# One warm-up product removed, and the second products of A moved behind chunk 5

## Chip, cores, metric

The kernel runs on the 8 cores of one Trainium2 chip. Each core works on its own eighth of the batch and no core talks to another. The metric is the device time in microseconds of the slowest core, over one execution.

## What is computed

64 sequences of 64 tokens with 256 features pass through three feed-forward networks (256 to 1024 to 256, relu between): one chosen by the sequence's label out of five, and two shared ones. A small gate network reads the three outputs of each sequence's first token and gives three weights; the result is the input plus the weighted sum.

```
def _dense(x, wi_, wo_):
    return jax.nn.relu(x @ wi_) @ wo_
s0 = _dense(x, swi[0], swo[0])
s1 = _dense(x, swi[1], swo[1])
wi_sel = wi[type_label]
wo_sel = wo[type_label]
h = jax.nn.relu(jnp.einsum('bsd,bdf->bsf', x, wi_sel))
eo = jnp.einsum('bsf,bfd->bsd', h, wo_sel)
gate_in = jnp.concatenate([eo[:, 0], s0[:, 0], s1[:, 0]], axis=-1)
w = jax.nn.softmax(jax.nn.relu(gate_in @ g1) @ g2, axis=-1)
w = w[:, :, None, None]
return eo * w[:, 0] + s0 * w[:, 1] + s1 * w[:, 2]
```

The function's result is added to x.

## The kernel before

A core has 8 sequences, 512 tokens. In the program the first shared network is called A, the second B, and the labelled ones are done in four units of 128 tokens: TWINS1, DUO1, DUO2 and TWINS2. A duo unit is two sequences of one label, a twins unit two sequences whose labels may differ, each with its own weights. Which sequence goes to which place is worked out on the chip from the labels.

**Precision.** A and B, and the second products of the duos, use fp32r operands split in two: a high part that ScalarE makes by a copy (`upper`, L570, for weights; the relu, L540, for hidden values) and a low part that VectorE makes as the difference (`lower`, L678; `low`, L661). A product is then three matmuls: high by high, low by high, high by low. What is not split runs as plain fp32, which is recorded as two MATMULs each.

**Chunks.** The 1024 hidden features are eight chunks of 128. For chunk f of A, the first product (`hidden_A(f)`, matmuls on L311) is six matmuls of 512 columns into the PSUM bank `hid[f % 4]`; ScalarE takes the relu, VectorE the low part, and the bank is then free for the chunk four further on (`hid_free`). The second product (`project_A(f)`, matmuls on L330) is twelve matmuls of 256 columns that add chunk f's share to the output banks. It needs the high and the low part of the half of swo_in in which chunk f lies (`w_lo_done`), and chunk f's low hidden part.

**The start.** Chunks 0 and 1 of A are computed in plain fp32 straight from the loaded data, with no split (L439, eight records): each waits for one half of x and one piece of swi_in. Ahead of them stands the warm-up (L432): one plain fp32 product (two records) of a tile of ones, which GpSimd fills by a memset, into bank 3, which nobody reads. It exists to keep TensorE active before the data is there.

**What sets the order.** Each engine runs an order written out by hand, in one block per engine, and all meet by semaphores. On TensorE the start reads: warm-up, chunks 0 and 1, hidden_A 2, 3, 4, project_A(0), hidden_A 5, 6, project_A(1), hidden_A 7, and then the first products of TWINS1 (`hidden_twins`, L400), project_A 2 and 3, and so on. ScalarE: the two halves of x, three pieces of swi_in, relu 0 and 1, the first half of swo_in, relu 2, 3, 4, the second half of swo_in, relu 5, then (after a wait on the placing table and two register loads) the copy of the TWINS1 tokens into `xs_raw` (L607), relu 6 and 7. VectorE: the choice of weights from the labels, the low parts of x and of swi_in, low parts 0 and 1, the low part of swo_in's first half, low parts 2, 3, 4, the placing table (`rank_batches`, `fill_places`, which ends with L750), low part 5, the second half of swo_in, low parts 6 and 7.

`hidden_twins(TWINS1, 0)` waits for its bank, for `xs_raw` and for the two first-layer weights that GpSimd's indirect DMAs gather (`gathered`). The DMA queue of SyncE issues x, swi_in and swo_in's two halves one after the other at the start; GpSimd issues the gathers as soon as the rows are named, and they share the bandwidth with swo_in.

Of the kernel before, what the change touches and what calls it, by code (L numbers as in the profile page):

```python
# [14 lines left out]
P = 128  # L15
# [24 lines left out]
GROUP = 32  # L40
GROUPS = P // GROUP
HIDS = 4
WARMUP = 1
FOUR = FC // 2


# [10 lines left out]
def splits_to(q):  # L57
    return sum(is_split(i) for i in range(q + 1))
# [37 lines left out]
def build(nc):  # L96
# [14 lines left out]
    with ctx:  # L111
        def sb(name, shape, dt=F32):
            return ctx.enter_context(nc.sbuf_tensor(name, shape, dt))

        def bank(name):
            return ctx.enter_context(nc.psum_tensor(name, [P, 512], F32))

        def sem(name):
            return ctx.enter_context(nc.semaphore(name))
# [26 lines left out]
        ones = sb("ones", [P, P])  # L146
# [15 lines left out]
        hid = [bank(f"hid{i}") for i in range(HIDS)]  # L162
# [19 lines left out]
        ones_done, warmed = sem("ones_done"), sem("warmed")  # L182
# [116 lines left out]
        def _(pe):  # L299
# [6 lines left out]
            def hidden_split(q, w_at, hi, lo, x0, n):  # L306
                hid_free(q)
                for c in range(DC):
                    o = w_at + c * P
                    for i, (w, x) in enumerate(((hi, x_hi), (hi, x_lo), (lo, x_hi))):  # L310
                        mm = pe.matmul(hid[q % HIDS][:, 0:n], w[:, o:o + P], x[:, c, x0:x0 + n],  # L311
                                       start=(c == 0 and i == 0), stop=(c == DC - 1 and i == 2))
                mm.then_inc(hid_full, 1)

            def hidden_A(f):
                pe.wait_ge(x_lo_done, DC)
                pe.wait_ge(w_lo_done, A_WI + f // 2)
                hidden_split(f, f * DC * P, *home[0], 0, TOK)
# [6 lines left out]
            def project_A(f):  # L325
                pe.wait_ge(w_lo_done, A_WO + 1 + f // FOUR)
                pe.wait_ge(h_lo_done, splits_to(f))
                for k in range(BLOCKS):
                    for i, (h, w) in enumerate(((h_hi, home[1][0]), (h_lo, home[1][0]), (h_hi, home[1][1]))):
                        mm = pe.matmul(A_to[k], h[:, f, k * P:(k + 1) * P], w[:, f * D:(f + 1) * D],  # L330
                                       start=(f == 0 and i == 0 and k % 2 == 0), stop=(f == FC - 1 and i == 2), skip_group_check=True)
                mm.then_inc(a_used, 1)
# [94 lines left out]
                                       skip_group_check=True)  # L427
                mm.then_inc(unit_done, 1)

            pe.wait_ge(ones_done, 1)  # L430
            for _ in range(WARMUP):
                pe.matmul(hid[HIDS - 1][:, :], ones[:, :], ones[:, 0:1].to_broadcast([P, 512]), start=True, stop=True)  # L432

            for c in range(DC):
                pe.wait_ge(x_loaded[c], 16)
# [7 lines left out]
            hidden_A(2)  # L443
            hidden_A(3)
            hidden_A(4)
            project_A(0)
            hidden_A(5)
            hidden_A(6)
            project_A(1)
            hidden_A(7)  # L450
# [85 lines left out]
        def _(act):  # L536
# [31 lines left out]
            def upper(k):  # L568
                src, hi, _, a, b = PIECES[k]
                act.activation(hi[:, a:b], src[:, a:b], ACT.Copy).then_inc(w_hi_done, 1)  # L570
# [310 lines left out]
```

## Time and profile before

| | us |
|---|---|
| three runs | 92.19, 101.13, 102.02 (median 101.13) |
| the profiled execution | 92.89 |
| its span, slowest core (3) | 90.8 |
| spans of the eight cores | 89.6 to 90.8 |
| TensorE busy on core 3 | 83.0 (91%) |
| VectorE, ScalarE, GpSimd busy | 39.9, 34.5, 20.0 |

Times in the trace are counted from the first instruction of the core. In its rows PE is TensorE, DVE VectorE, ACT ScalarE, POOL GpSimd, and SPq SyncE's DMA queue. Durations of matmuls overlap: where one follows the other without a wait, the distance of two starts is what a matmul costs, and the duration given is longer. A number in square brackets is idle time ahead of the instruction, and behind the arrow stands what ended it ("issue" where the profile shows nothing that did).

### The profile page before, as it was taken

Reading aid. Unit: us, or ns where it says so; the run is one execution under the profiler, and the core shown is the slowest. Engines: PE = TensorE matmul, PEld = TensorE weight load, DVE = VectorE, ACT = ScalarE, POOL = GpSimd, SP = SyncE. Lnnn points to the kernel's source line nnn. Section 1 sums busy time; section 2 is a strip of 40 time slices with the busy share of each in tenths; the row PEclk is TensorE's granted clock in tenths of the full one; section 3 lists DMA queues with packets and bytes.
Section 4 is the critical chain, followed back from the end, with each engine's and each line's share of the span. In section 5 each row is a group of like instructions: output and inputs, shape, how many; then the busy total and the mean of one; then the engine's idle time right before and its main releaser. Section 6 shows DMA issues by size and latency. Waiting matters only on the chain.

```text
span 90.8 us, 1378 instructions; the slowest of 8 cores (89.6 to 90.8 us)
## 1 busy us (share of the span) xinstructions
PE 83.0 (91%) x536; PEld 64.5 (71%) x536; DVE 39.9 (44%) x77; ACT 34.5 (38%) x57; POOL 20.0 (22%) x27
## 2 busy tenths in 40 slices
PE   5499991999999999999999999999999999999930
PEld 2134680989339999867999349866688899689930
DVE  0289645985700001830348305358444352108940
ACT  4423819425340404831283254977243420020000
POOL 1005887307674000004803200400400000000000
PEclk9999999999999999999999999999999999999998
DMA  1969999999999989999999949998012400000053
GB/s 45 285 142 310 312 349 334 332 343 350 357 318 354 318 332 365 332 321 339 332 347 318 338 179 188 283 323 311 9 58 78 153 0 0 7 0 0 0 166 65
DMA packets 5462, 20.40 MB, mean 225 GB/s; under 512 B 976, under 2 KB 2384, under 8 KB 3664
## 3 DMA queue, kind: packets, MB, share of 16 engines
q0 software_dynamic: 1920, 13.11, 42.0%
q1 hardware_dynamic: 3120, 6.89, 26.0%
q10 hardware_dynamic: 416, 0.32, 1.1%
q8 instruction: 4, 0.07, 0.3%
q14 instruction: 2, 0.02, 0.0%
HBM read 19.27 MB, written 1.05 MB: 224 GB/s over the span
## 4 chain that ended last, share of the span: by engine, by line
PE 78%; DMA 10%; SPq 3%; DVE 2%; ACT 1%; issue 1%
PE hid L311 17%; PE out_bank L330 13%; DMA raw<-swo_in 10%; PE hid L365 8%; PE job_bank L425 8%; PE hid L400 8%; PE out_bank L349 7%; PE job_bank L380 7%; PE job_bank L349 6%; SPq L218 2%; PE hid L412 2%; DVE home_lo L678 1%; ACT home_hi L570 1%; PE job_bank L496 1%; SPq L221 1%
## 5 line engine op out<-in xcount | busy, mean ns | idle before, releaser
L678 DVE TENSOR_TENSOR home_lo<-raw,home_hi 128x1024 fp32r<-128x1024 f32 (+1 forms) x13 | 14.1, 1100 | 9.2 <-ACT home_hi L570 9.1
L661 DVE SCALAR_TENSOR_TENSOR h_lo<-hid,h_hi 128x512 fp32r<-128x512 f32 x18 | 12.1, 688 | 11.2 <-ACT h_hi L540 11.2
L540 ACT ACTIVATE h_hi<-hid 128x512 fp32r<-128x512 f32 x18 | 10.4, 596 | 11.9 <-PE hid L311 9.2
L570 ACT ACTIVATE home_hi<-raw 128x1024 fp32r<-128x1024 f32 (+1 forms) x13 | 12.1, 956 | 3.7 <-DMA raw<-swo_in 2.0
L311 PE MATMUL hid<-x_hi,home_hi 128*128 128x512 f32 x28 | 11.7, 417 | 0.0
L330 PE MATMUL out_bank<-home_hi,h_hi 128*128 128x256 f32 x32 | 9.4, 294 | 1.8 <-DVE home_lo L678 1.8
L311 PE MATMUL hid<-x_lo,home_hi 128*128 128x512 f32 x28 | 11.0, 392 | 0.0
L311 PE MATMUL hid<-x_hi,home_lo 128*128 128x512 f32 x28 | 10.9, 390 | 0.0
L330 PE MATMUL out_bank<-home_hi,h_lo 128*128 128x256 f32 x32 | 9.0, 282 | 0.0
L330 PE MATMUL out_bank<-home_lo,h_hi 128*128 128x256 f32 x32 | 9.0, 282 | 0.0
L258 POOL DMA_INDIRECT raw<-wo_in,row_of x6 | 5.6, 941 | 14.9 <-PE job_bank L425 13.5
L661 DVE SCALAR_TENSOR_TENSOR duo_lo<-hid,duo_hi 128x512 fp32r<-128x512 f32 x2 | 1.4, 692 | 16.0 <-ACT duo_hi L540 16.0
L258 POOL DMA_INDIRECT raw<-wi_in,row_of x6 | 6.6, 1102 | 7.9 <-DVE row_of L729 6.5
L330 PEld LDWEIGHTS out_bank<-home_hi,h_hi 128*128 128x128 f32 x32 | 6.1, 190 | 3.1 <-DVE home_lo L678 2.2
L296 POOL DMA_INDIRECT e_rows<-unit_out,row_to x4 | 4.3, 1068 | 17.3 <-ACT unit_out L576 17.0
L365 PE MATMUL hid<-xs_raw,raw 128*128 128x128 f32 x64 | 7.7, 276 | 0.0
L365 PEld LDWEIGHTS hid<-xs_raw,raw 128*128 128x128 f32 x64 | 7.4, 192 | 0.4 <-issue 0.4
L425 PE MATMUL job_bank<-raw,h_plain 128*64 128x256 f32 x64 | 7.3, 382 | 0.0
L400 PE MATMUL hid<-raw,xs_raw 128*64 128x512 f32 x32 | 7.3, 598 | 0.0
L439 PE MATMUL hid<-x_raw,raw 128*128 128x512 f32 x8 | 5.7, 875 | 1.2 <-DMA raw<-swi_in 1.2
L311 PEld LDWEIGHTS hid<-x_hi,home_hi 128*128 128x128 f32 x28 | 5.3, 189 | 1.4 <-issue 0.6
L425 PEld LDWEIGHTS job_bank<-raw,h_plain 128*64 128x64 f32 x64 | 4.4, 137 | 2.5 <-issue 0.4
(103 smaller groups left out, 137.4 us busy)
## 6 DMA issues: line engine op xcount, KB each, us to landing
raw<-swo_in SPq DMA_DIRECT2D x2, 512.0 KB, 9.8
raw<-swi_in SPq DMA_DIRECT2D x1, 1024.0 KB, 9.6
raw<-swo_in SPq DMA_DIRECT2D x1, 1024.0 KB, 7.6
raw<-swi_in SPq DMA_DIRECT2D x3, 256.0 KB, 5.9
g_sb<-g_in SPq DMA_DIRECT2D x1, 768.0 KB, 9.0
x_raw<-x_in SPq DMA_DIRECT2D x2, 256.0 KB, 3.8
xs_raw<-xt_in SPq DMA_DIRECT2D x1, 512.0 KB, 11.3
e_out<-e_rows SPq DMA_DIRECT2D x1, 512.0 KB, 4.3
```

Source lines behind the costliest of these rows:

```text
L258: pool.indirect_dma_start(raw_job[j][i][:, :], None, w, bass.IndirectOffsetOnAxis(row_of[:, j:j + 1], 0)).then_inc(gathered[j][i], 16)
L311: mm = pe.matmul(hid[q % HIDS][:, 0:n], w[:, o:o + P], x[:, c, x0:x0 + n], start=(c == 0 and i == 0), stop=(c == DC - 1 and i == 2))
L330: mm = pe.matmul(A_to[k], h[:, f, k * P:(k + 1) * P], w[:, f * D:(f + 1) * D], start=(f == 0 and i == 0 and k % 2 == 0), stop=(f == FC - 1 ...
L349: mm = pe.matmul(B_to[k], h[:, f, k * P:(k + 1) * P], w[:, f * D:(f + 1) * D], start=(f == 0 and i == 0), stop=(f == FC - 1 and i == 2))
L365: mm = pe.matmul(hid[q % HIDS][:, g * PT:(g + 1) * PT], raw_job[j][0][:, o:o + P], xs_raw[:, c, x0:x0 + PT], start=(g == 0 and c == 0), st ...
L380: mm = pe.matmul(unit_bank(u)[:, 0:D], h[:, f, 0:PT], w[:, f * D:(f + 1) * D], start=(f == 0 and i == 0), stop=(f == FC - 1 and i == 2))
L400: mm = pe.matmul(to[i * S:(i + 1) * S], xs_raw[:, c, x0:x0 + S], w[:, half, c], start=(c == 0), stop=(c == DC - 1), skip_group_check=True)
L425: mm = pe.matmul(unit_bank(u)[i * S:(i + 1) * S, 0:D], h_plain[:, f, i * S:(i + 1) * S], raw_job[j][1][:, f * D:(f + 1) * D], start=(f == ...
L540: act.activation(to, frm, how).then_inc(hid_taken, 1)
L570: act.activation(hi[:, a:b], src[:, a:b], ACT.Copy).then_inc(w_hi_done, 1)
L661: dve.scalar_tensor_tensor(out=to, in0=frm, scalar=0.0, in1=upper_part.bitcast(F32), op0=ALU.max, op1=ALU.subtract).then_inc(h_lo_done, 1)
L678: dve.tensor_tensor(lo[:, a:b], src[:, a:b], hi[:, a:b].bitcast(F32), ALU.subtract).then_inc(w_lo_done, 1)
```

## The change

Two edits, both in TensorE's order. The warm-up product and TensorE's wait for the tile of ones go; the tile itself and its memset stay, since ScalarE reads it. `project_A(0)` is issued behind `hidden_A(5)` in place of ahead of it. No other engine's order is touched.

```diff
@@ -40,7 +40,6 @@
 GROUP = 32
 GROUPS = P // GROUP
 HIDS = 4
-WARMUP = 1
 FOUR = FC // 2
@@ -427,9 +426,6 @@
                                        skip_group_check=True)
                 mm.then_inc(unit_done, 1)
 
-            pe.wait_ge(ones_done, 1)
-            for _ in range(WARMUP):
-                pe.matmul(hid[HIDS - 1][:, :], ones[:, :], ones[:, 0:1].to_broadcast([P, 512]), start=True, stop=True)
 
             for c in range(DC):
                 pe.wait_ge(x_loaded[c], 16)
@@ -443,8 +439,8 @@
             hidden_A(2)
             hidden_A(3)
             hidden_A(4)
+            hidden_A(5)
             project_A(0)
-            hidden_A(5)
             hidden_A(6)
             project_A(1)
             hidden_A(7)
```

## Rows read from the trace of the kernel before

**Rows 1.** The page: TensorE's busy time, and the 40 slices of 2.27 us.
```profile
PE 83.0 (91%) x536; PEld 64.5 (71%) x536; DVE 39.9 (44%) x77; ACT 34.5 (38%) x57; POOL 20.0 (22%) x27
...
PE   5499991999999999999999999999999999999930
...
GB/s 45 285 142 310 312 349 334 332 343 350 357 318 354 318 332 365 332 321 339 332 347 318 338 179 188 283 323 311 9 58 78 153 0 0 7 0 0 0 166 65
```

**Rows 2.** The chain that ended last, in order of time: start, us, what.
```profile
4.00 9.47 DMA raw<-swo_in
...
14.59 1.24 DVE home_lo L678
...
17.56 2.75 PE hid L311 x12
20.30 1.43 PE out_bank L330 x12
...
81.26 5.86 PE job_bank L349 x48
```

**Rows 3.** Timeline of core 3, TensorE: start, us, line, what [idle before].
```profile
1.00 2.07 PE L432 MATMUL hid<-ones 128*128 128x512 f32 x2 [1.00 <-POOL ones L254]
4.27 5.68 PE L439 MATMUL hid<-x_raw,raw 128*128 128x512 f32 x8 [1.20 <-DMA raw<-swi_in]
...
13.65 0.39 PE L311 MATMUL hid<-x_hi,home_lo 128*128 128x512 f32 x1
15.87 0.38 PE L330 MATMUL out_bank<-home_hi,h_hi 128*128 128x256 f32 x1 [1.82 <-DVE home_lo L678]
...
23.05 3.65 PE L400 MATMUL hid<-raw,xs_raw 128*64 128x512 f32 x16
```

**Rows 4.** The list of cores: span and granted clock.
```profile
core 2: 90.4 us, clock 0.994
core 3: 90.8 us, clock 0.997
...
core 5: 90.4 us, clock 1.000
```

**Rows 5.** TensorE's timelines of cores 1, 5 and 2: the first second-layer product.
```profile
14.92 0.39 PE L330 MATMUL out_bank<-home_hi,h_hi 128*128 128x256 f32 x1 [0.22 <-DVE home_lo L678]
...
15.58 0.38 PE L330 MATMUL out_bank<-home_hi,h_hi 128*128 128x256 f32 x1 [0.78 <-issue]
...
15.54 0.28 PE L330 MATMUL out_bank<-home_hi,h_hi 128*128 128x256 f32 x1
```

**Rows 6.** Timeline of core 3, VectorE.
```profile
11.18 1.28 DVE L661 SCALAR_TENSOR_TENSOR h_lo<-hid,h_hi 128x512 fp32r<-128x512 f32 x2
...
15.73 1.88 DVE L661 SCALAR_TENSOR_TENSOR h_lo<-hid,h_hi 128x512 fp32r<-128x512 f32 x3
...
19.86 0.17 DVE L750 CAST batch_of<-batch_f 128x8 int32<-128x8 f32 x1
```

**Rows 7.** Timeline of core 3, ScalarE.
```profile
21.47 0.82 ACT L607 ACTIVATE xs_raw<-x_raw 128x128 f32 x2 [1.89 <-issue]
```

**Rows 8.** Timeline of core 3, TensorE, four narrow stretches: single opening records.
```profile
6.96 1.06 PE L439 MATMUL hid<-x_raw,raw 128*128 128x512 f32 x1
...
7.81 0.85 PE L439 MATMUL hid<-x_raw,raw 128*128 128x512 f32 x1
...
8.50 0.59 PE L439 MATMUL hid<-x_raw,raw 128*128 128x512 f32 x1
...
8.93 0.59 PE L439 MATMUL hid<-x_raw,raw 128*128 128x512 f32 x1
```

**Rows 9.** TensorE's timelines of cores 2 and 4: the opening products.
```profile
4.79 6.82 PE L439 MATMUL hid<-x_raw,raw 128*128 128x512 f32 x8 [1.72 <-DMA raw<-swi_in]
...
5.38 5.90 PE L439 MATMUL hid<-x_raw,raw 128*128 128x512 f32 x8 [2.31 <-DMA raw<-swi_in]
```

## The prediction, made before the changed kernel was run

> **What bounds the kernel now.** I read the page first. TensorE is busy 83.0 of 90.8 us; its line over the slices is full from the third slice almost to the end, except for a 1 in the seventh (13.6 to 15.9 us) [rows 1]. So the end is set by TensorE, and only what shortens or lengthens its own line of work moves the time. The chain of waits agrees: it begins with a transfer of swo_in that lands at 13.47, passes through ScalarE and then VectorE's low part of that weight (14.59 to 15.82), and from 15.87 to the last product it is TensorE alone [rows 2]. After that only VectorE's last term and the output's transfer follow. There is one hole in TensorE on the slowest core: chunk 4's last first-layer product starts at 13.65, and the first second-layer product waits until 15.87 for home_lo [rows 3].
>
> The list of cores comes next, because the time is that of the slowest. Core 3 has 90.8 us (90.75 by its last instruction), cores 2 and 5 90.4 (core 2 90.39), the other five less [rows 4]. The hole is no common one: on cores 1 and 5 the same product waits 0.22 and 0.78 us, and core 6 lies between them; on core 2 it follows the last chunk-4 product without a wait, and cores 0, 4 and 7 look like core 2 [rows 5]. Why they differ is seen in the opening products (below): the core whose clock rises late is still computing when the weight arrives.
>
> The profiled execution took 92.89 us, so 2.1 us lie around its 90.8 us span. The three plain runs were 92.19, 101.13 and 102.02 us. The profile belongs to the level of the first. Nothing in the trace shows the 9 us that the median of the three has more, so my sum is made on 92.89 us, and the upper level enters the range only.
>
> **Part 1: chunk 5 ahead of the second products.** One chunk is six products; twelve take 2.75 us in the chain [rows 2], so 1.375 us. Core 3 after the change: chunk 4 is issued by 13.65 + 0.23 = 13.88, chunk 5 by 15.25, and home_lo is still the last to come, so project_A(0) starts at 15.87 as before. The 1.375 us of chunk 5 are gone from behind it. What chunk 5 needs is there: its bank was emptied by VectorE at 11.18 + 1.28 = 12.46 [rows 6], and its weights are those of chunk 4's piece. Chunks 6 and 7 need banks 2 and 3, emptied by the first two of the three low parts that run from 15.73 to 17.61, so by about 16.4 and 17.0, against new starts at 17.4 and 20.2: neither waits. The twins need bank 0, free at 17.61.
>
> What is late next is the twins' product, which stood at 23.05 [rows 3]. Without a new wait it would start at 23.05 - 1.375 = 21.68. But it reads xs_raw, which ScalarE finishes at 21.47 + 0.82 = 22.29 [rows 7]. That copy hangs on the placing table, which VectorE ends at 19.86 + 0.17 = 20.03 [rows 6], followed by register loads on ScalarE; none of it is moved. VectorE runs the placing steps behind chunk 4, whose time is set by swo_in. Add 0.05 us, as from home_lo's end at 15.82 to the product at 15.87, and the twins start at 22.34. Core 3 gains **0.71 us**, not 1.375, and waits 0.66 us at a new place. Queued behind that wait is all that TensorE has left; nothing passes it. In ScalarE's line chunk 5's relu comes earlier, but the copy behind it waits for the placing table all the same. The twins' gathered weights are no limit: the GB/s line sums to 4.8 MB by 18.2 us [rows 1], about what x, the A weights, the small tables (2.75 MB) and the first two gathers (2.1 MB) need.
>
> Core 5 would gain about 1.0 us by its hole (a product at 14.64 in place of 15.58, and a dearer first one), and its copy, 0.29 us earlier than core 3's, holds it to 0.7. Cores 1 and 6 gain 0.5 and 0.6, since their holes are shorter than chunk 5. On cores 0, 2, 4 and 7 two pieces of work of a full engine change places: gain 0, cost 0, since the number of switches between the two kinds of product is the same. Between bounds of 0 and 1.375 us for one core the row nearest to it decides: for core 3 that of the copy.
>
> New spans: core 3 90.05, core 5 89.7, core 2 still 90.4. So the slowest is now a core that had no hole, and the kernel gains 90.75 - 90.39 = **0.36 us**. Everything behind moves forward by at most 0.7 us. The stretches from 25 to 87 us have no wait on a transfer in the chain, so I take it as handed through.
>
> **Part 2: no warm-up product.** It is two records, from 1.00 to 3.07 us. The real products start at 4.27, released by swi_in's transfer [rows 3], so no time of the engine is freed: it now idles the whole 4.27 us. The price is that of the clock. Of the eight opening records on core 3 the one at 6.96 us lasts 1.06 us and the next starts 0.85 us later; those at 8.50 and 8.93 last 0.59 us and lie 0.43 apart [rows 8]. That is the 1.2 and the 2.4 GHz level, and the step falls into the fifth record, at about 8.3 us, 4 us after the products began. The eight last 5.68 us on core 3, 5.90 on core 4 and 6.82 on core 2 [rows 3, 9]. Each microsecond of delay of the rise costs half a microsecond, so the 1.14 us between cores 3 and 2 mean a rise 2.3 us later. The warm-up is the same 2.07 us on all of them. It did not save any core from at least 4 us at the low level. I therefore take **0** for its removal. The bounds: if the warm-up counted from its own start, removal would delay the rise by 4.27 - 1.00 = 3.27 us and cost 1.64; in the other direction the engine waits for swi_in either way, so nothing is freed, and only a rise that comes up to 2.3 us earlier on a core like core 2, as core 3's did, would give it up to 1.1 us.
>
> The Trainium skill speaks against this edit: by its page "TensorE: Matmul & The Clock Gate" (Part 1: The HAM clock gate) the array's clock is halved by default and activity releases it, so a product ahead of the real ones ought to help. It says too that the point of the change moves from run to run, with which the spread over the cores agrees. By the first rule the cost is the 1.64 us above, by the second none can be seen.
>
> **Sum.** 92.89 - 0.36 - 0 = **92.5 us**. Its own range is 91.7 to 93.3.
>
> **The rivals.**
> - A, chance 0.20: the warm-up did bring the rise forward. For it: the core with the short pause after it, core 3 (1.20 us), has 5.68 us, and core 2 with 1.72 us has 6.82 [rows 3, 9]. Against it: core 4 has the longest pause, 2.31 us, and 5.90 us [rows 9]. The place is the opening products and chunks 2 and 3, and the price falls whole on cores without a hole: core 2's 90.4 + 1.64 = 92.0, so 94.2 us in all. It turns slower than before once the rise is more than 0.7 us later (half of that eats the 0.36 us), and slower by over 2% (94.75 us) only from 4.4 us.
> - B, chance 0.20: no difference. Which core is slowest depends on when transfers land and the clock rises; if before's other runs were bound by a core without a hole, as core 2 nearly was, part 1 gives nothing: 92.9 us.
> - C, chance 0.06: the copy for the twins is ready earlier than I think, or core 2 was an accident, and chunk 5's whole time shows: 92.89 - 1.375 = 91.5 us.
> - My forecast has 0.50; 0.04 is left for other causes.
>
> **How the numbers follow.** 92.5 us is the likeliest. Forecast, B and C lie in 91.5 to 93.3, A reaches 94.2. The median of three runs may again fall on the upper level, as two of the three did; a change at the start moves that level as little, to 100.7 to 102.2 us. To hold 8 in 10 the range must reach there: 91.5 to 102.2. A measurement of this kernel can tell about 2% from no change. Between like runs: faster by over 2% would need 91.0 us or less, which is more than C gives and so needs a cause that I don't see, 0.05; slower by over 2% needs A at more than its bound, or an unseen cost, 0.08; within 2%, 0.87.
>
> **What would show it.** On a core with a late swo_in: six more first-layer products ahead of project_A(0), that product's wait down from 1.8 to about 0.4 to 0.7 us, and a new wait of some 0.6 us ahead of the first twins product, released by ScalarE's xs_raw. On cores with a late clock: neither wait. The opening eight products between 5.6 and 7.1 us as before; if all eight cores lie at 6.9 to 7.0 with slow records in chunk 2, part 2 is wrong and A holds. If project_A(0) never waits on any core and the slowest span is below 89.6, C holds.

## The result, and the profile after

| | before | changed |
|---|---|---|
| median of the runs, us | 96.8 (92.19 to 102.02, 4 runs) | 101.52 (101.34 to 101.85, 4 runs; a fifth execution took 102.79) |
| profiled execution, us | 92.89 | 101.34 |
| ratio, changed to before | | 1.1011, 95% interval 1.0899 to 1.1123 |
| spans of cores, us | 89.6 to 90.8 | 89.0 to 90.0, and 98.9 and 99.2 on cores 0 and 1 |

The changed kernel is slower: by 10% in the ratio, and by 5% in the medians, because before's executions are themselves a mixture of some at 92 and some at 101 to 102 us. Its 101.52 us lies in the stated range, which reached to 102.2 us, but the forecast was 92.5 us; the range reached so far only to cover the level on which two of before's three runs had lain, not because the mechanism forecast leads there. The ratio sets executions of the changed kernel in which some cores have a granted clock of 0.84 against the executions of before that have none, since the changed kernel had no other kind.

The list of cores of the changed kernel (core, span, mean granted clock of TensorE):

```profile
core 0: 98.9 us, clock 0.840
core 1: 99.2 us, clock 0.840
core 2: 89.8 us, clock 0.994
core 3: 89.8 us, clock 0.996
...
core 6: 89.0 us, clock 1.000
```

Against [rows 4] two things stand here at once. Six cores are a little faster than in before (89.0 to 90.0 against 89.6 to 90.8), as the move was to bring about. Two neighbours are 9 us longer, at a lower clock. The page of core 1 shows where that begins: PEclk is the granted clock in tenths over 40 slices of 2.48 us, and it turns to 8 in the seventh slice and stays.

```profile
PE   0199999999999999999999999999999999999980
...
PEclk9999998888888888888888888888888888888888
```

The PE line has no hole as in [rows 1]; core 1 had hardly one before (0.22 us [rows 5]). It is no wait that costs the time now: TensorE is full and does less. The same stretches of core 1 and core 3 (us, busy time and count by engine, PEclk, DMA share, GB/s):

```profile
15.00:25.00 10.00, 10.00 (x52) 7.18 (x53) 7.05 (x21) 3.87 (x8) 5.24 (x9) 0.81 1.00 341
60.00:80.00 20.00, 20.00 (x107) 15.82 (x107) 9.04 (x11) 8.77 (x14) 1.93 (x2) 0.81 0.22 71
...
15.00:25.00 10.00, 10.00 (x57) 7.13 (x58) 7.29 (x21) 4.51 (x8) 6.03 (x10) 1.00 0.98 332
60.00:80.00 20.00, 19.89 (x139) 16.07 (x135) 8.04 (x11) 6.80 (x12) 0.96 (x1) 1.00 0.17 57
```

The first two lines are core 1, the last two core 3. From 60 to 80 us core 1 does 107 matmuls, core 3 139 (not the same ones, since core 1 is behind by then, so the counts give the direction only). The granted clock is 0.81 on the one and 1.00 on the other. The step can be seen in the timeline of core 1, and core 3's follows for comparison:

```profile
4.53 5.60 PE L435 MATMUL hid<-x_raw,raw 128*128 128x512 f32 x8 [4.53 <-DMA raw<-swi_in]
...
14.08 0.39 PE L310 MATMUL hid<-x_hi,home_lo 128*128 128x512 f32 x1
14.31 0.39 PE L310 MATMUL hid<-x_hi,home_hi 128*128 128x512 f32 x1
14.54 0.41 PE L310 MATMUL hid<-x_lo,home_hi 128*128 128x512 f32 x1
...
15.04 0.43 PE L310 MATMUL hid<-x_hi,home_hi 128*128 128x512 f32 x1
15.31 0.43 PE L310 MATMUL hid<-x_lo,home_hi 128*128 128x512 f32 x1
...
15.83 0.30 PE L329 MATMUL out_bank<-home_hi,h_hi 128*128 128x256 f32 x1
...
4.38 6.71 PE L435 MATMUL hid<-x_raw,raw 128*128 128x512 f32 x8 [4.38 <-DMA raw<-swi_in]
...
16.18 0.39 PE L310 MATMUL hid<-x_hi,home_lo 128*128 128x512 f32 x1
16.40 0.28 PE L329 MATMUL out_bank<-home_hi,h_hi 128*128 128x256 f32 x1
...
22.14 2.37 PE L399 MATMUL hid<-raw,xs_raw 128*64 128x512 f32 x10
```

At 14.54 us, with the second product of chunk 5, a product of core 1 grows from 0.39 to 0.41 and then 0.43 us, and the starts lie 0.27 apart in place of 0.23. project_A(0) starts without a wait on both cores, as on all eight. The opening products last 5.60 and 6.71 us, no longer than with the warm-up [rows 3, 9].

### The profile page after: what moved, and what is told of

It reads as the page before. It is cut to its first block, busy times and chain, and to the rows that moved or that the text cites. A ratio compares the mean times of both kernels' runs of the same rounds, so it can differ in the third digit from the quotient of the medians.

```text
span 99.2 us, 1374 instructions; the slowest of 8 cores (89.0 to 99.2 us)
## 1 busy us (share of the span) xinstructions
PE 91.7 (92%) x534; PEld 72.2 (73%) x534; DVE 39.9 (40%) x77; ACT 34.6 (35%) x57; POOL 19.3 (19%) x27
## 4 chain that ended last, share of the span: by engine, by line
PE 92%; DMA 3%; DVE 0%; SPq 0%; issue 0%
PE hid L310 22%; PE out_bank L329 13%; PE hid L364 9%; PE job_bank L424 9%; PE hid L399 9%; PE out_bank L348 7%; PE job_bank L379 7%; PE job_bank L348 7%; PE hid L435 6%; DMA raw<-swi_in 3%; PE hid L411 2%; PE job_bank L492 1%; PE hid L509 1%; PE hid L481 1%; DVE twin_h L815 0%; PE hid L500 0%
## 5 line engine op out<-in xcount | busy, mean ns | idle before, releaser
L310 PE MATMUL hid<-x_lo,home_hi 128*128 128x512 f32 x28 | 11.9, 423 | 0.0
L310 PE MATMUL hid<-x_hi,home_lo 128*128 128x512 f32 x28 | 11.9, 423 | 0.0
L329 PE MATMUL out_bank<-home_hi,h_lo 128*128 128x256 f32 x32 | 9.7, 304 | 0.0
L329 PE MATMUL out_bank<-home_lo,h_hi 128*128 128x256 f32 x32 | 9.7, 304 | 0.0
L364 PE MATMUL hid<-xs_raw,raw 128*128 128x128 f32 x64 | 9.2, 309 | 0.0
L364 PEld LDWEIGHTS hid<-xs_raw,raw 128*128 128x128 f32 x64 | 8.8, 223 | 0.5 <-issue 0.5
L424 PE MATMUL job_bank<-raw,h_plain 128*64 128x256 f32 x64 | 8.9, 440 | 0.0
L399 PE MATMUL hid<-raw,xs_raw 128*64 128x512 f32 x32 | 8.9, 705 | 0.0
L329 PEld LDWEIGHTS out_bank<-home_hi,h_hi 128*128 128x128 f32 x32 | 7.0, 220 | 1.1 <-issue 1.0
L310 PEld LDWEIGHTS hid<-x_hi,home_hi 128*128 128x128 f32 x28 | 5.9, 211 | 2.1 <-issue 1.3
```

Of the source, the lines that this page charges most:

```text
L364: mm = pe.matmul(hid[q % HIDS][:, g * PT:(g + 1) * PT], raw_job[j][0][:, o:o + P], xs_raw[:, c, x0:x0 + PT], start=(g == 0 and c == 0), st ...
L399: mm = pe.matmul(to[i * S:(i + 1) * S], xs_raw[:, c, x0:x0 + S], w[:, half, c], start=(c == 0), stop=(c == DC - 1), skip_group_check=True)
L424: mm = pe.matmul(unit_bank(u)[i * S:(i + 1) * S, 0:D], h_plain[:, f, i * S:(i + 1) * S], raw_job[j][1][:, f * D:(f + 1) * D], start=(f == ...
```

## The experiments

Each kernel was run beside the kernel before on the same chip, in lots of several kernels, one chip to a lot. What had to be counted is how often a pair of neighbouring cores (0 and 1, 2 and 3, 4 and 5, 6 and 7) has a low granted clock (a mean under 0.97, mostly 0.84), so each execution gives four pairs. Neighbours go together: over all counted executions, one of a pair was low without the other in 2 of 1088 pairs. How many executions a kernel got was not the same for all, so medians of the whole mix are a coarse measure. "Like against like" is the ratio of the executions without a low pair to before's executions without one.

| kernel | low pairs | executions with none | those, median us | before, same lots: low pairs; executions with none |
|---|---|---|---|---|
| changed (all three lots; before beside the last two) | 42 of 68 | 0 of 17 | | 31 of 112; 8 of 28 |
| no warm-up, old order | 28 of 56 | 0 of 14 | | 31 of 112; 8 of 28 |
| move alone, one warm-up | 23 of 56 | 0 of 14 | | 31 of 112; 8 of 28 |
| move, two warm-ups | 17 of 120 | 16 of 30 | 91.7 | 62 of 224; 14 of 56 |
| old order, two warm-ups | 11 of 104 | 16 of 26 | 92.1 | 43 of 204; 19 of 51 |
| move, three warm-ups | 15 of 24 | 0 of 6 | | 12 of 92; 13 of 23 |
| changed, pause at 16 us | 18 of 24 | 0 of 6 | | 12 of 92; 13 of 23 |
| changed, x zero | 0 of 48 | 12 of 12 | 91.85 | 12 of 92; 13 of 23 |
| move, two warm-ups of zeros | 11 of 32 | 1 of 8 | 91.9 | 31 of 112; 6 of 28 |
| changed, pause ahead of chunk 4 | 10 of 52 | 6 of 13 | 92.4 | 31 of 112; 6 of 28 |
| move, one warm-up, that pause | 0 of 48 | 12 of 12 | 92.6 | 0 of 92; 23 of 23 |
| move, two warm-ups, that pause | 4 of 48 | 9 of 12 | 92.4 | 0 of 92; 23 of 23 |

In the last two lots of the changed kernel before's median is 101.8 and 101.9 us, as that of the changed kernel: what the change takes away is the executions at 92 us, none in 12 there (none in 17 in all) where before had 8 of 28. The mean over the executions of these two lots is 101.8 against 99.3 us, 2.5% more.

### First: the change again, and its halves

The changed kernel as it is:

> The changed kernel once more, beside the kernel before. Its five runs were 101.3 to 102.8 us, with two or more neighbouring cores at a granted clock of 0.84 and spans near 99, all other cores at 89.0 to 90.0; four runs of before were 92.19, 92.47, 101.13 and 102.02. Theory T (the change itself brings the lower granted clock about): at least four of five rounds again at 101 to 103 us while before has some at 92. Theory N (it is chance, the same for both kernels): a mixture of some 92 and some 101, as before has. In both, cores at a clock of 0.99 or more keep spans of 89.0 to 90.0.

Six executions, 101.52 to 102.10 us (median 101.8), 16 of 24 pairs low. Before had 18 of 68 on the same chip, and 4 of 17 executions at 91.92 to 92.42. Theory T holds here. Undisturbed cores had spans of 88.9 to 90.1.

The removal alone:

```diff
-            pe.wait_ge(ones_done, 1)
-            for _ in range(WARMUP):
-                pe.matmul(hid[HIDS - 1][:, :], ones[:, :], ones[:, 0:1].to_broadcast([P, 512]), start=True, stop=True)
```

> Before without the warm-up product, project_A(0) where it was. If the missing warm-up is what brings the lower clock: nearly all rounds at 101 to 103 us. If the moved second products are: as before, with rounds at 92. If it is chance: a mixture. Undisturbed cores: if the warm-up gave nothing, spans of 89.6 to 90.8 as before and the eight opening records take 5.6 to 7.0 us; if it brought the rise of the clock forward (rival A), the opening takes 6.5 us or more on most cores and spans reach 91 to 92.

Eight executions, 101.55 to 102.48 us, 17 of 32 pairs low. The cores that kept their clock had a mean of 89.6 us, as before's 89.6 on that chip. So the removal costs nothing where the clock stays up, and is enough to bring the low clock.

The move alone:

```diff
             hidden_A(4)
-            project_A(0)
             hidden_A(5)
+            project_A(0)
```

> Before with project_A(0) behind hidden_A(5), the warm-up kept. If closing TensorE's hole at 14 to 16 us brings the lower clock: nearly all rounds at 101 to 103 us. If only the missing warm-up does: as before. If chance: a mixture. Undisturbed cores: no wait ahead of project_A(0) over 0.7 us, spans of 89 to 90.4, so 0 to 0.7 us less than before on cores whose swo_in comes late.

Six executions, 101.19 to 101.80 us, none of them undisturbed, 10 of 24 pairs: too few to tell it from before.

The move with `WARMUP = 2`:

> As the one before, with two warm-up products (4 records) in place of one, so that TensorE works from 1.0 to some 4.7 us and runs into the opening products. If the warm-up's length decides the rise of the clock (rival A): the opening eight records take under 5.6 us on every core, spans fall by 0.5 to 1 us. If it doesn't: 5.6 to 7.0 us as before. If a warm-up protects from the lower granted clock, more rounds at 92 us than with one.

Twelve executions, six at 91.43 to 91.86 us; 6 of 48 pairs low; like against like 0.9938 (0.9904 to 0.9971). The timeline of core 1:

```profile
1.00 3.78 PE L432 MATMUL hid<-ones 128*128 128x512 f32 x4 [1.00 <-POOL ones L254]
4.57 2.00 PE L439 MATMUL hid<-x_raw,raw 128*128 128x512 f32 x4
6.89 1.95 PE L439 MATMUL hid<-x_raw,raw 128*128 128x512 f32 x4 [0.32 <-DMA raw<-swi_in]
9.84 0.47 PE L311 MATMUL hid<-x_hi,home_hi 128*128 128x512 f32 x1 [0.99 <-DVE home_lo L678]
```

Four opening records now take 2.0 us. By [rows 8] four take 3 x 0.43 + 0.59 = 1.9 us at the higher clock and 3 x 0.85 + 1.06 = 3.6 us at the lower, so it is the higher one. A second warm-up product does bring the rise forward. The first alone did not in the profiles: the opening lasts 5.7 to 6.8 us with it on before's eight cores, and 5.3 to 6.7 without it on the changed kernel's. The time won turns into waits on transfers (0.32 and 0.99 us).

### Second: the longer warm-up in the old order, a third product, a pause, and zero data

Before with `WARMUP = 2`:

> Before's order with two warm-up products. Counted over executions as pairs of neighbouring cores (0 and 1, 2 and 3, ...) whose granted clock is near 0.84: before 18 of 68 pairs, the changed kernel 26 of 44, without the warm-up alone 17 of 32, with the move alone 10 of 24, the move with two warm-ups 6 of 48. Theory W (a long warm-up, by bringing the rise of the clock to 4.4 to 6.9 us, lowers the count whatever the order): below 8 of 48 here too, and an all-undisturbed execution at 92.2 or a little more, since TensorE, early, waits longer at 14 us. Theory O (it was the order that made the difference in that kernel): 25% or more of the pairs, as before. Undisturbed spans: W or O alike 89.5 to 90.5, 0.3 to 0.7 us above the moved order with two.

Theory W: thirteen executions, ten at 91.76 to 92.38; 4 of 52 pairs low, where before had 12 of 92; like against like 0.9971 (0.9946 to 0.9997).

The move with `WARMUP = 3`:

> The moved order with three warm-up products. They end near 5.2 us, the third at the higher clock on some cores, so the opening products start up to 0.6 us later than with two. Theory W: as few low pairs as with two (6 of 48) or fewer, the opening eight records all at 0.59 us on most cores, undisturbed spans 88.6 to 89.7 as with two. Theory P (pauses protect; they came from TensorE being early): fewer pauses than with two, so more low pairs.

Six executions, all at 102.02 to 102.39 us, 15 of 24 pairs low: theory W, as worded, fails. Two stretches of core 1, which kept its clock, and the same of core 2, which did not:

```profile
5.00:9.00 4.00, 3.31 (x8) 1.25 (x8) 3.33 (x14) 1.13 (x2) 1.20 (x1) 1.00 0.89 216
10.00:20.00 10.00, 10.00 (x55) 8.70 (x56) 8.16 (x20) 5.55 (x9) 5.94 (x6) 1.00 1.01 342
...
5.00:9.00 4.00, 4.00 (x10) 1.35 (x8) 3.36 (x14) 1.18 (x2) 1.16 (x1) 1.00 0.82 209
10.00:20.00 10.00, 10.00 (x46) 8.67 (x47) 8.22 (x21) 5.78 (x9) 5.74 (x6) 0.81 1.01 332
```

The clock is low from 10 us on core 2, some 4 us sooner than in the changed kernel; core 2 was full from 5 to 9 us, core 1 paused 0.69. In this one profile the two pairs that fell, 2 with 3 and 6 with 7, had all four cores full in that stretch (4.00 of 4.00 us); of the other two pairs core 1 (3.31) and core 4 (3.62) paused. That pointed to pauses, and to their place. It is no more than a pointer: core 6 fell too, and it idled when it did. Its clock goes down near 9.4 us, within a pause from 9.02 to 10.52 (core 6, the rows as above):

```profile
9.00:9.50 0.50, 0.02 (x1) 0.00 (x0) 0.00 (x0) 0.50 (x1) 0.34 (x1) 0.97 0.74 254
9.50:10.00 0.50, 0.00 (x0) 0.00 (x0) 0.36 (x1) 0.43 (x2) 0.35 (x1) 0.81 0.69 274
```

The changed kernel with a wait added ahead of project_A(0):

```diff
             hidden_A(5)
+            pe.wait_ge(h_lo_done, splits_to(4))
             project_A(0)
```

> The changed kernel with one added wait: project_A(0) also waits for chunk 4's low part, which ends near 17.6 us, so TensorE pauses 0.7 to 1.7 us between 15.5 and 17.7 us on every core. Theory P (a pause at 14 to 16 us, which before had on some cores, keeps the clock up): low pairs fall from 26 of 44 to a quarter or less, and some executions are wholly undisturbed at 93 us. Theory W (what counts is how the clock rises, which is over by then): half of the pairs or more stay low. The low clock began at 14.2 to 15.5 us so far, so if it begins ahead of the pause the pause can't help. Undisturbed spans: 90 to 91.5.

Six executions, 102.19 to 103.61 us, 18 of 24 pairs low. The timeline of core 3:

```profile
15.54 0.43 PE L310 MATMUL hid<-x_hi,home_hi 128*128 128x512 f32 x1
...
17.07 0.42 PE L329 MATMUL out_bank<-home_hi,h_hi 128*128 128x256 f32 x1 [0.56 <-DVE h_lo L658]
```

The product at 15.54 is already a long one (0.43 us): the clock fell ahead of the pause at 16.5 us, and on all eight cores the granted clock is 0.81 from 16.0 us on. The pause came too late, so it says nothing of an earlier one.

The changed kernel with zeros for x:

```diff
-        "x_in": np.ascontiguousarray(by_outputs)
+        "x_in": np.zeros((DC, P, TOK), np.float32)
```

> The changed kernel with zeros in place of x as it is fed to the networks (the x that is added at the end stays), so that every product of TensorE is zero while each instruction and wait is the same. Theory L (the low clock answers to the current that the products draw): no pair at 0.84, all executions at 91.5 to 92.5 us. Theory M (it answers to the pattern of activity in time, whatever the data): half of the pairs or more at 0.84 and all executions near 101.5 us. This also shows the changed kernel's order undisturbed on all eight cores: the prediction had 92.5 us for it.

Twelve executions, all at 91.46 to 92.36 us, no low pair in 48: theory L. The instructions and waits are those of the changed kernel, so the low clock answers to the data of the products. That fits theory L, but no run measures a current. It is also the changed kernel undisturbed: 0.9965 of before (0.9934 to 0.9996). The waits of TensorE on its core 6, and the row of the wait:

```profile
PE hid L399 <- ACT xs_raw L603: 0.7, 1, 0.7
PE hid L310 <- DVE home_lo L674: 0.4, 1, 0.4
```

```profile
22.15 1.08 PE L399 MATMUL hid<-raw,xs_raw 128*64 128x512 f32 x4 [0.65 <-ACT xs_raw L603]
```

There is the new wait of the forecast: 0.65 us ahead of the twins, released by xs_raw, and none ahead of project_A(0) [rows 2, 3]. The other seven cores wait for neither.

### Third: the halves counted on another chip

The four kernels of the first lot once more, with before beside them.

> The changed kernel again, with the next three on one chip, to count how often pairs of neighbouring cores drop to a granted clock of 0.84. So far: before 30 of 160 pairs, the changed kernel 26 of 44. If the change is the cause and not the chip it met: again above 40% of the pairs, no execution or hardly one at 92, while before on this chip has fewer. If it was the chip: the same share as before has here. Undisturbed cores 88.9 to 90.1.

16 of 24 pairs, none of six executions undisturbed, median 101.77 us; before 13 of 44 pairs, and 4 of 11 executions undisturbed. It is the change.

> The move alone, warm-up kept; 10 of 24 pairs low so far against 18 of 68 of before on the same chip, which is too few to tell. If the move has a share of its own: above 35% here and clearly above before's share on this chip. If only the missing warm-up counts: before's share, near 20%.

13 of 32 pairs, none of eight executions undisturbed (101.05 to 102.37 us). With the first lot 23 of 56 against before's 31 of 112: the share I looked for, but of a size that chance can give. Counted by executions, which is what the time of the slowest core goes by, the move alone had none undisturbed in 14, as the removal alone, where before had 8 in 28.

> The warm-up's removal alone; 17 of 32 pairs so far against before's 18 of 68. If the removal is enough: about half of the pairs again, as the changed kernel. If it was chance: before's share.

11 of 24 pairs, none of six undisturbed (101.57 to 102.42 us). With the first lot 28 of 56: the removal is enough. This kernel keeps the hole ahead of project_A(0), and in its profile the hole did not protect one of the pairs. Core 7 (clock 0.839) paused 1.30 us there, up to 15.58, and its clock fell within the pause; its neighbour, core 6, was full and fell 0.2 us later:

```profile
15.58 0.42 PE L330 MATMUL out_bank<-home_hi,h_hi 128*128 128x256 f32 x1 [1.30 <-DVE home_lo L675]
```

```profile
14.00:15.00 1.00, 0.27 (x2) 0.00 (x0) 0.70 (x1) 1.00 (x3) 0.73 (x2) 1.00 1.07 357
15.00:16.00 1.00, 0.42 (x3) 0.42 (x4) 1.00 (x2) 1.00 (x3) 1.00 (x1) 0.87 0.94 344
16.00:17.00 1.00, 1.00 (x9) 1.00 (x9) 1.00 (x3) 0.67 (x1) 0.73 (x2) 0.81 0.98 377
```

> The move with two warm-up products; 6 of 48 so far, 6 of 12 executions undisturbed at 91.7 us. If the longer warm-up protects: again 5 to 20% of the pairs and at least half of the executions undisturbed, those at 0.990 to 0.998 of before's undisturbed time. If that was chance: as many low pairs as the move with one warm-up.

4 of 24 pairs, three of six at 91.71 to 91.85 us, like against like 0.9942 (0.9865 to 1.002).

### Fourth: early clock or early pause

Two warm-up products with zeros as moving operand:

```diff
+            pool.memset(none[:, :], 0.0).then_inc(ones_done, 1)
...
-                pe.matmul(hid[HIDS - 1][:, :], ones[:, :], ones[:, 0:1].to_broadcast([P, 512]), start=True, stop=True)
+                pe.matmul(hid[HIDS - 1][:, :], ones[:, :], none[:, 0:1].to_broadcast([P, 512]), start=True, stop=True)
```

> The move with two warm-up products whose moving operand is zero in place of one. Low pairs so far: before 43 of 204, the move with one warm-up 23 of 56, with two 10 of 72. Theory A (what protects is that the clock rises early, at 4.0 to 6.9 us): zero data raises the clock as early and the count stays near 14%. Theory C (what protects is that the current grows in steps, the warm-up drawing some): the clock rises as early, but the count goes to 40% or more. Undisturbed spans as with two, 88.4 to 89.7.

11 of 32 pairs, one of eight executions undisturbed (91.92 us). Its core 1 opens as early as with ones:

```profile
4.67 1.96 PE L440 MATMUL hid<-x_raw,raw 128*128 128x512 f32 x4
```

The share is between the two theories' numbers, nearer to C (the same kernel with ones had 7 of 48 in this lot, below); with this count the question stays open.

The changed kernel with a wait ahead of chunk 4:

```diff
             hidden_A(3)
+            pe.wait_ge(w_hi_done, A_WO + 1)
             hidden_A(4)
```

> The changed kernel with one added wait: hidden_A(4) also waits for the high part of swo_in's first half, which ScalarE ends at 12.9 to 14.6 us, so TensorE pauses 0.3 to 2 us ahead of chunk 4, that is ahead of the 14 to 16 us at which the clock fell. Theory P' (a pause between the rise of the clock and 14 us keeps it up; the pause of the earlier experiment came too late): low pairs fall from 42 of 68 to a quarter or less. Theory A (only the way in which the clock rises counts): half or more stay low. Undisturbed spans 89.5 to 90.8.

10 of 52 pairs, six of thirteen executions undisturbed at 92.04 to 93.00 us. The changed kernel had 42 of 68 and none in 17. One wait, with no other edit, takes the low clock back to what before has. The pause on core 2 of its profile:

```profile
13.85 0.50 PE L310 MATMUL hid<-x_hi,home_hi 128*128 128x512 f32 x1 [0.93 <-DVE h_lo L658]
```

(The releaser is the profile's guess; the added wait is the one on the high part of swo_in.) In this undisturbed execution cores 3, 4 and 6 paused there too (0.20, 0.47 and 0.22 us), cores 0, 1, 5 and 7 not at all, so pair 0 and 1 kept its clock without one. The price is 1.0039 (0.9998 to 1.0079), like against like. Theory P' holds for the count: this wait lowers it. How long a pause it takes, and on which core of a pair, is not shown. It is not the whole of the matter, since the removal alone, which keeps before's hole ahead of project_A(0), had half of its pairs low, one of them with 1.30 us of pause on one core as shown.

The old order and the moved one with two warm-ups, on that chip:

> Before's order with two warm-up products, 4 of 52 pairs low so far, beside the moved order with two on the same chip (10 of 72 so far). If the move has a cost of its own in low pairs, this one has fewer again; if two warm-ups settle it for both, both lie at 5 to 20%. Undisturbed executions: 92.0 to 92.3 us.

7 of 52 pairs, six of thirteen executions undisturbed, like against like 0.9986 (0.9943 to 1.003).

> The moved order with two, beside the one before. Undisturbed executions 91.4 to 91.9 us, 0.3 to 0.5 us less than the order of before with two, by what the move gives when no clock falls; low pairs 5 to 20%, or more than in the run before if the move has a cost of its own.

7 of 48 pairs, seven of twelve executions undisturbed, 0.9961 (0.9929 to 0.9993), median of all 91.83 us against before's 101.78. With two warm-ups the move shows no cost of its own in low pairs, and keeps its gain.

### Last: the pause with warm-ups

The early wait in the moved order with `WARMUP = 1`, then 2:

> The move with one warm-up product, and the wait for swo_in's high part ahead of chunk 4. Low pairs so far: changed kernel 42 of 68 without that wait and 10 of 52 with it; the move with one warm-up 23 of 56 without it. Theory P' (the pause ahead of 14 us protects): 5 to 20% here. Theory A (only the rise counts): 35% or more as without it. Undisturbed executions 92.0 to 92.5 us.

> The same with two warm-up products: if both protect and add up, under 10% of the pairs and most executions at 91.7 to 92.3 us, which would make it the best kernel by its median. If with two warm-ups the clock, raised early, falls ahead of 12 us where it falls at all, this pause comes too late and the share stays near the 17 of 120 of the kernel without it.

This chip let before alone: 0 of 92 pairs, 92.54 us. The first had 0 of 48 and 1.0013 (0.9985 to 1.0041), which tells nothing. The second had 4 of 48, three of twelve executions at 101.92 to 102.76 us, where before had none. So pause and two warm-ups do not add up, and two warm-ups (with that pause) are no protection on every chip.

## Why the prediction was wrong

**Which step failed.** "I therefore take 0 for its removal", and with it the sentence that "the upper level enters the range only". I priced the warm-up by the rise of the clock alone and set the two upper runs aside as something that "a change at the start moves that level as little". The runs show that it moves how often they come: 28% of the pairs low in before on the two chips of the halves (31 of 112), 50% without the warm-up (28 of 56), 62% with both edits (42 of 68). One low pair makes the whole execution 9 us longer, as the time is that of the slowest core: with half of the pairs low, no execution was left at 92.

**Part 1, order of work: right in the main.** Where no clock falls, project_A(0) no longer waits, the twins wait for xs_raw (0.65 us on one core of the zero-x kernel, forecast 0.66), and cores with a late clock wait for neither, as core 3 above. The gain was 0.35% (0.04 to 0.66%), forecast 0.36 of 92.89 us or 0.39%; the interval is as wide as the gain, so that the two agree so closely is in part luck. Two small terms were off. From xs_raw's end to the twins' start I took 0.05 us; on that core it was 0.25, from 21.90 to 22.15, so the 0.65 hits 0.66 by luck. And of the hole I left a wait of 0.4 to 0.7 us ahead of project_A(0); none of the eight cores there shows it: on that core home_lo was done at 15.48, and the last product of chunk 5 began at 15.47.

**Part 1, cover: perhaps missed.** I called the hole of 1.8 us idle time to be filled. Filling it also made TensorE's load unbroken from the rise of the clock to 14 us and beyond on the cores where that hole lay. A wait ahead of chunk 4, a little earlier, does bring the count down (42 of 68 to 10 of 52). That the hole itself protected is not shown, and core 7 without the warm-up fell within one of 1.30 us. How much of the 62% is due to the move rather than the removal is not settled (23 of 56 for the move alone against 31 of 112).

**Part 2 and rival A.** The opening products last 5.3 to 6.7 us in the changed kernel and end at 9.9 to 11.3 us over its eight cores, against 5.7 to 6.8 and 10.0 to 11.6 with the warm-up: the rise of the clock is where it was, and A is wrong. The slower side came by another mechanism, which none of my cases named. **B and C** do not fit either: with the clock up the kernel gains 0.35%, far from the 1.5% of C; from the nothing of B it is only just apart (0.04% at the least).

**A limit that I passed over.** The granted clock here is 0.81 on two neighbours and 1.00 on the rest. The Trainium skill, "TensorE: Matmul & The Clock Gate" (Part 1: The HAM clock gate), speaks beside the clock gate of a peak-current limit that takes TensorE to 13/16 of its clock under dense products and is not tripped by all-zero operands. The 0.81 and the zero-x kernel agree. It has the four cores of a die go together; here two neighbours fall while the other six keep their clock, and the measurement decides. I read this page of the Trainium skill for the gate and passed over the limit, though two of before's three runs lay 9 us up.

**Open.** Why the missing warm-up, 1 to 3 us into the span, changes what happens at 14 us is not shown. Two warm-ups help, three do not, and two of zeros lie between. A rise of both neighbours at nearly the same time is one reading, which was not tried. The traces at hand bear it out in part. In the eleven profiles with real data and at most one warm-up product, before's among them, the opening products of two neighbours end within 0.45 us of each other in 14 of 44 pairs, and 10 of these 14 are low, against 9 of the other 30 (a bound chosen after the fact). Four that were as close kept their clock, and so did 11 of 24 pairs in the profiles with two warm-ups of ones, which are of undisturbed executions only. Closeness may raise the share; it does not decide alone.

## What to carry to other kernels

Where runs fall on two levels, the share of the upper level is a quantity that a change can move, and with eight cores it weighs more than any wait: count it, core by core, ahead of arguing from one undisturbed trace. A pause of the busiest engine early on may be worth more than the time it takes; fill it only with such a count beside. Of the kernels tried the moved order with two warm-up products has the lowest time like against like, 0.994 to 0.996 of before, and 16 of 30 executions on the lower level where before had 14 of 56. The old order with two comes as near by that share (16 of 26 against 19 of 51). On the chip where before never had a low pair neither was run without the added pause.

## What the runs showed that I had not expected

- The low clock is taken by pairs of neighbouring cores, from 14.2 to 16.9 us on in the three profiles of the changed kernel and from 9.4 to 10.1 us with three warm-ups, and it can begin while TensorE of one core of the pair idles. The means of 0.83 to 0.84 in nearly all low cores say that it stays to the end.
- With a granted clock of 0.81 the 512-column products of core 1 lie 0.263 us apart in place of 0.228, a factor of 1.15, less than 1 / 0.81 = 1.23.
- The kernel before had 0 of 92 pairs low on one chip and 18 of 68 on another: one chip does not tell it.
- With zero data it did not appear (0 of 48), so the changed kernel timed on zeros would have passed for 0.35% faster, and its loss of every execution at 92 us would not have been seen.
